# VectorE makes the low parts of all weight chunks in a one-layer decoder; GpSimd keeps the sums of the rotations, the gate product and the softmax totals

**Profiler page.** How to read it: one execution, slowest core, us unless ns; L and a number is a source line. 1 busy time by engine, 2 the same in 40 slices (tenths; PEclk the granted TensorE clock), 3 DMA queues, 4 the chain that set the end, 5 groups by cost and what they waited for, 6 DMA issues and landing times.

```text
span 499.0 us, 5180 instructions; the slowest of 8 cores (495.0 to 499.0 us)
## 1 busy us (share of the span) xinstructions
PE 442.5 (89%) x1992; PEld 325.4 (65%) x1992; DVE 374.8 (75%) x349; ACT 283.6 (57%) x290; POOL 236.7 (47%) x80
## 2 busy tenths in 40 slices
PE   4999999989989988968777999879699999799984
PEld 4777886757757666645556776657467776577763
DVE  2625645977997897998897878876957788956884
ACT  3533415478787764464634465746657777567750
POOL 0000140501281797779575567564535758536640
PEclk8999999998999999988999899989989999999998
DMA  7997005999999985964404274575969999998001
GB/s 184 292 282 295 40 0 176 273 331 340 348 333 320 306 304 182 331 238 175 171 0 168 85 253 141 197 253 194 336 231 321 336 338 338 350 351 320 1 0 34
DMA packets 18007, 114.42 MB, mean 229 GB/s; under 512 B 2206, under 2 KB 2634, under 8 KB 4798
## 3 DMA queue, kind: packets, MB, share of 16 engines
q1 hardware_dynamic: 17982, 114.08, 67.9%
HBM read 113.66 MB, written 0.41 MB: 229 GB/s over the span
## 4 chain that ended last, share of the span: by engine, by line
PE 53%; DVE 27%; issue 6%; ACT 5%; DMA 4%; POOL 4%; DVEq 0%; SPq 0%; ACTq 0%; POOLq 0%
PE PS L324 15%; PE PS L325 14%; PE PS L326 14%; DVE LO L296 9%; PE PS L1203 4%; DVE VAR L350 4%; DMA RAW<-weights_dram 3%; DVE EL L1086 2%; ACT HI L289 2%; DMA CR<-context_dram 2%; POOL T L466 2%; DVE MORE_LO L296 2%; DVE NM L1071 1%; POOL TOTAL L516 1%; DVE OF L1101 1%
## 5 line engine op out<-in xcount | busy, mean ns | idle before, releaser
L289 ACT ACTIVATE HI<-RAW 128x2048 fp32r<-128x2048 f32 x79 | 150.4, 1913 | 66.7 <-PE PS L326 43.5
L296 DVE TENSOR_TENSOR LO<-RAW,HI 128x2048 fp32r<-128x2048 f32 x58 | 162.0, 2809 | 32.1 <-ACT HI L289 32.1
L296 POOL TENSOR_TENSOR LO<-RAW,HI 128x2048 fp32r<-128x2048 f32 x18 | 101.7, 5656 | 107.0 <-ACT HI L289 107.0
L324 PE MATMUL PS<-HI,XH 128*100 128x512 f32 x264 | 108.3, 410 | 4.7 <-DVE LO L296 3.7
L325 PE MATMUL PS<-HI,XL 128*100 128x512 f32 x264 | 106.7, 404 | 0.0
L326 PE MATMUL PS<-LO,XH 128*100 128x512 f32 x212 | 85.5, 404 | 0.0
L296 POOL TENSOR_TENSOR MORE_LO<-MORE_RAW,HI 128x2048 fp32r<-128x2048 f32 x9 | 51.2, 5693 | 25.9 <-ACT HI L289 25.9
L324 PEld LDWEIGHTS PS<-HI,XH 128*100 128x100 f32 x264 | 44.9, 170 | 25.0 <-DVE LO L296 4.3
L325 PEld LDWEIGHTS PS<-HI,XL 128*100 128x100 f32 x264 | 45.0, 171 | 16.9
L289 ACT ACTIVATE HI<-MORE_RAW 128x2048 fp32r<-128x2048 f32 x24 | 46.1, 1922 | 16.5 <-PE PS L326 16.4
L296 DVE TENSOR_TENSOR MORE_LO<-MORE_RAW,HI 128x2048 fp32r<-128x2048 f32 x15 | 47.9, 3204 | 1.9 <-ACT HI L289 1.9
(11 more groups left out here) (165 smaller groups left out, 767.8 us busy)
## 6 DMA issues: line engine op xcount, KB each, us to landing
RAW<-weights_dram SPq DMA_DIRECT2D x79, 1024.0 KB, 7.9
MORE_RAW<-weights_dram SPq DMA_DIRECT2D x24, 1024.0 KB, 9.2
CR<-context_dram SPq DMA_DIRECT2D x8, 361.0 KB, 10.7
RAW<-weights_dram SPq DMA_DIRECT2D x4, 256.0 KB, 8.0
XT<-x_t_dram SPq DMA_DIRECT2D x1, 400.0 KB, 18.4
R<-x_dram SPq DMA_DIRECT2D x1, 400.0 KB
out_dram<-R SPq DMA_DIRECT2D x2, 200.0 KB
DECAY<-decay_dram SPq DMA_DIRECT2D x1, 312.5 KB
```

The costliest lines, as they stand in the source:

```text
L289: act.activation(c.HI[:, chunk % HI_N, :], raw, ACT.Copy).then_inc(c.w_hi, 1)
L296: eng.tensor_tensor(low, raw, c.HI[:, chunk % HI_N, :].bitcast(F32), ALU.subtract).then_inc(made, 1)
L324: pe.matmul(out, xh, wh, start=first, stop=False, skip_group_check=True)
```

**Timings so far.**

- time, median of 3 executions (lowest to highest): 501.59 us (500.11 to 502.66)
- span of the profiled execution, slowest core: 499.0 us (all cores 495.0 to 499.0)
- busy: TensorE, VectorE, ScalarE, GpSimd: 442.5, 374.8, 283.6, 236.7 us
- low parts on VectorE, 128x2048: into LO, into MORE_LO: 58 at 2.81 us, 15 at 3.20 us
- low parts on GpSimd, 128x2048: into LO, into MORE_LO: 18 at 5.66 us, 9 at 5.69 us
- sums of the retention's rotations on GpSimd, 100x512: 4 at 4.98 us
- softmax totals on GpSimd: 20 at 1.20 us
- chain that ended last, by engine: TensorE 53%, VectorE 27%, issue 6%, ScalarE 5%, DMA 4%, GpSimd 4%
- granted TensorE clock, mean of each die: 0.965 and 0.965

**Computes.**

```python
x = _layernorm(x + _L0_attn_ref(x, Wq, Wk, Wv, Wg, Wo, g_norm_weight))      # retention, 8 heads
x = _layernorm(x + _L0_xattn_ref(x, ctx, wq, wk, wv, wo, wk_ctx, wv_ctx, q_norm_w, k_norm_w))
x = _layernorm(x + _L0_ffn_ref(x, w_gate, w_up, w_down))
# x (8, 100, 1024); ctx (8, 722, 1024); FFN width 4096
# retention: rope(q), rope(k); scores = (q k^T) * decay; o = scores v
#   o = o * rsqrt(mean(o^2) + eps) * g_norm_weight * silu(g);  return o @ Wo
# cross attention: q, k rms-normed per head and rotated; k_full = [k_ctx, k]; v_full = [v_ctx, v]
#   probs = softmax(q k_full^T / sqrt(128) + mask);  return (probs v_full) @ wo
# FFN: (silu(x @ w_gate.T) * (x @ w_up.T)) @ w_down.T
```

**Change tried.**

`POOL_LO` and its semaphore are removed. VectorE makes every chunk's low part in the order of the chunks, those of the attention's output projection at two fixed places in each group, and ScalarE's places for the high parts of chunks 51 to 55 are set to fit. GpSimd keeps the rotations' sums (`rope`, `head_rope`), `gates`, the four tables and `totals`.

```diff
-POOL_LO = (5, 31, 33, 35, 37, 39, 41, 43, 47, 48, 49, 50, 52, 55, 57) + tuple(
-    range(C_FFN + 3, C_END, 3))
...
 def wait_lo(c, eng, chunk):
-    if chunk in POOL_LO:
-        eng.wait_ge(c.w_lo_pool, POOL_LO.index(chunk) + 1)
-    else:
-        eng.wait_ge(c.w_lo, chunk + CK - sum(x < chunk for x in POOL_LO))
+    eng.wait_ge(c.w_lo, chunk + CK)
...
-def vector_lo(c, dve, chunk):
-    if chunk not in POOL_LO:
-        split_lo(c, dve, chunk, c.w_lo)
+def vector_lo(c, dve, chunk):
+    wait_hi(c, dve, chunk)
+    raw, low = raw_and_low(c, chunk)
+    dve.tensor_tensor(low, raw, c.HI[:, chunk % HI_N, :].bitcast(F32),
+                      ALU.subtract).then_inc(c.w_lo, 1)
...
-HI_AT = ((C_AWO + 3, 1, 3), (C_AWO + 4, 2, 1), (C_AWO + 5, 2, 4), (C_AWO + 6, 3, 3))
-POOL_HALVES, VECTOR_AT = (2, 4), 3
+HI_AT = ((C_AWO + 3, 1, 3), (C_AWO + 4, 2, 1), (C_AWO + 5, 2, 4), (C_AWO + 6, 3, 1),
+         (C_AWO + 7, 3, 3))
+VECTOR_AT = ((2, 4), (2, 5), (2, 5), (2, 5))
...
# gpsimd_program
-        if step + 2 in POOL_LO:
-            low(step + 2)
...
-            if g < KV_N - 1 and b in POOL_HALVES:
-                split_lo_half(c, pool, C_AWO + (1, 2, 4)[g], POOL_HALVES.index(b), c.w_lo_pool)
-    low(39)
-    low(41)
-    head_rope(0)
-    low(43)
-    head_rope(1)
-    low(47)
-    low(48)
-    head_rope(2)
+    for e in range(3):
+        head_rope(e)
     for g in range(KV_N):
         totals(g)
         if g < 2:
             head_rope(3 + g)
-    for chunk in POOL_LO[POOL_LO.index(55):]:
-        low(chunk)
...
# scalar_program
-        if g == KV_N - 1:
-            split_hi(c, act, C_FFN - 1)
...
# vector_program
     for step in range(C_SELF, C_AWO):
-        if step < C_Q3:
+        if step + 2 < C_AWO:
             vector_lo(c, dve, step + 2)
...
     for g in range(KV_N):
         for b in range(KB):
             exponential_lo(KB * g + b)
...
-            if g >= 2 and b == VECTOR_AT:
-                vector_lo(c, dve, C_AWO + 2 * g - 1)
+            if b in VECTOR_AT[g]:
+                vector_lo(c, dve, C_AWO + 2 * g + VECTOR_AT[g].index(b))
...
-        else:
-            vector_lo(c, dve, C_AWO + 2 * g)
...
     vector_lo(c, dve, C_FFN)
     layernorm_vector(c, dve, 1, ())
+    vector_lo(c, dve, C_FFN + 1)
```

More of the change, by code:

```diff
@@ L178, in semaphores @@
     sem = lambda n: ctx.enter_context(nc.semaphore(n))
-    c.w_lo_pool = sem("w_lo_pool")
     c.w_hi, c.w_lo, c.chunk_used, c.consts_in = (
@@ L289, in split_hi @@
     act.activation(c.HI[:, chunk % HI_N, :], raw, ACT.Copy).then_inc(c.w_hi, 1)
-def split_lo(c, eng, chunk, made):
-    wait_hi(c, eng, chunk)
+def vector_lo(c, dve, chunk):
+    wait_hi(c, dve, chunk)
     raw, low = raw_and_low(c, chunk)
[L296 to L308, removed]
-def vector_lo(c, dve, chunk):
-    if chunk not in POOL_LO:
-        split_lo(c, dve, chunk, c.w_lo)
+    dve.tensor_tensor(low, raw, c.HI[:, chunk % HI_N, :].bitcast(F32),
+                      ALU.subtract).then_inc(c.w_lo, 1)
 def weight(c, chunk, k):
@@ L476, in gates @@
                            ALU.mult).then_inc(c.gate_made, 1)
-    def low(chunk):
-        split_lo(c, pool, chunk, c.w_lo_pool)
-    for step in range(C_RET - 1, C_SELF):
+    for step in range(C_RET, C_SELF):
         ended = RET_PANELS[(step - C_RET) // 2 - 1] if C_RET + 2 <= step <= C_RWO and \
```

**Outcome.** The edit saved 2.9% of the run time.

The kernel after takes 488.2 us (median) against 501.6 us before, a ratio of 0.971 with a 95% interval of 0.968 to 0.975. The median of 488.2 us includes two of six executions in a slower state with a lower granted clock on one die (501.5 and 519.6 us), which the ratio leaves out; the other four have a median of 487.2 us. In the profiled executions the slowest core goes from 499.0 to 487.0 us and the median core from 496.7 to 480.5 us.

The account below looks back on a forecast made before the run. The prediction took VectorE, partly held up by GpSimd's low parts, to bound 160 to 243 us, and TensorE to be 94% busy in FFN. 501.6 - 9 - 2 - 3 - 1 = 486.6 us, taken as 487.5, between 479 and 499.

Parts of the forecast that it names:

- The blocked scalings and stretched low parts: From 160 to 243 us: about 15 us back from four scalings, 12 from low parts, 18 us added; gain 9 us.
- largest single entry: Between 160 and 243 us: two VectorE low parts stretched beside GpSimd's, 12.37 us, would take 4.56 us.
- FFN: In FFN, TensorE is 94% busy, so hardly more than 1 us comes out.
- 3 us behind the second layernorm: After the second layernorm the first low parts are no longer stretched: a gain of 3 us.
- Attention: Five more low parts on VectorE (11 us), but totals freed from GpSimd's low parts and stretched operations shorter: gain 2 us.
- The way to the other side: Attention groups: two low parts ahead delay each by up to 4.6 us, ending at 505 us; slower by over 0.5%: 0.12.
- The sum: Whole kernel: 501.6 - 9 - 2 - 3 - 1 = 486.6 us, taken as 487.5 us.

**Why the prediction was right on the whole and wrong in two of its terms.**

The main cause of the measured outcome is that GpSimd's low parts kept VectorE from its own work. With VectorE making all low parts and GpSimd doing fifteen subtractions of 128x1024 beside it that nothing waited for, the kernel took 498.1 us against 488.2 us, and FFN 153.1 us against 141.2 us (152.8 us before the change); with fifteen fills of 2.68 us, which read nothing, FFN stayed at 141.2 us and the kernel took 486.2 us. The Trainium skill, page "SBUF — State Buffer", section "Who interferes with whom", says that a VectorE instruction with two SBUF inputs contends with a GpSimd instruction that reads SBUF, and not with one that only writes it. By that rule the subtractions cost time and the fills do not, and both runs agree. The second large cause is a loss: the order of VectorE's low parts in the last attention group cost about 4 us of what FFN and the first stretch gave.

- **The blocked scalings and stretched low parts (mechanism right, the size in part luck).** The prediction read that a 100x4 scaling took 4.15 and 4.78 us because GpSimd was subtracting, and took 9 us off between 160 and 243 us. After the change they take 0.17 and 0.55 us, and up to the first softmax shift 9.3 us are gained (0.8 up to the first layernorm, 8.5 behind it). With the eight low parts from chunk 31 to 47 put back on GpSimd, two scalings took 3.88 and 4.76 us again and 6.7 of the 8.5 us were lost. Its largest single entry was wrong, though: the pair of low parts that went from 12.37 to 4.48 us lay ahead of the first layernorm, where ScalarE's high parts and TensorE's pace took over, and brought at most the 0.8 us where 7.8 us were counted. Behind the layernorm it was the other way round: on one core (0) VectorE's busy time fell by 5.8 us (48.6 to 42.8) but the stretch by 9.3 us (55.7 to 46.4), with TensorE's mean granted clock up from 0.91 to 1.00. That 9 us were forecast and 9.3 measured is partly luck.
- **FFN (the term that was mis-sized).** The prediction took 3 us behind the second layernorm and "hardly more than 1 us" from FFN, because TensorE was 94% busy there. Measured are 11.6 us together. The 94% left 6% of a long stretch idle: on the slowest core TensorE was busy for 135.6 of 144 us in FFN before (344 to 488 us, mean granted clock 0.98), and for 131.3 of 132 us after (344 to 476 us, clock 1.00). So of the 12 us about 8 are idle time and 4 are busy time: after two pauses of 3.6 and 3.0 us the granted clock fell (to a mean of 0.79 from 432 to 440 us) and the same work took longer. Of 8.4 us idle TensorE spent 0.2 us on a low part of GpSimd and the rest on VectorE's operations, such as a low part that took 6.70 us because GpSimd was in one of its own. What the sum lacked was a count of the time in which the two engines exclude each other: before, 32 low parts of 2.28 us on VectorE and 16 of at least 4.63 us on GpSimd, 147 us out of 152.8 us. By the timelines of the slowest core one engine or the other had a low part open for 136 of the 144 us. TensorE by itself needs about 141 us for the stretch, as the time after shows, so both were near their limit, and TensorE had to stop for VectorE a few times. After, it is 48 x 2.29 = 110 us out of 141.2 us, and TensorE sets the pace. With FFN's low parts alone put back on GpSimd the stretch took 151.7 us and the kernel 498.4 us.
- **Attention (wrong in sign).** The prediction expected 2 us of gain because the softmax totals would no longer stand behind GpSimd's low parts. The stretch from the first shift to the second layernorm got 5.1 us longer, nearly all of it in the last group (16.4 to 23.3 us, less 2.4 us behind it). The totals now wait for VectorE's low parts instead of GpSimd's own: the 20 of them rose from 1.20 to 1.49 us on average. The way to the other side that the prediction named, low parts ahead of the exponentials' low parts, is what happened, in one group of four. Moving two of them to the end of that group, with all of them still on VectorE, took it to 18.9 us, and 18.5 us with ScalarE's high parts moved too; the kernel then took 481.2 us. So the order was at fault for the loss, not the engine. The forecast gain of 2 us did not come even so: with both moved the stretch from the first shift to the second layernorm took 93.4 us, against 92.8 us before. Part of the last group's 6.9 us is clock: from 300 to 332 us the eight cores' mean granted clocks were 0.95 to 1.00 before and 0.84 to 0.95 after.
- **The sum.** The sum took off 15 us and came to 486.6 us, and the forecast was 487.5 us; 488.2 us were measured. That is near because two errors cancel: FFN's 7.6 us too few and attention's 7.1 us too many. The stretches of the median core add up to 15.8 us, but the slowest core gains 12 us only, as the cores lie further apart after the change (476.7 to 487.0 us, before 495.0 to 499.0 us). Up to the first layernorm they lie 4.7 us apart (before the change 4.1 us). What is new is the stretch from there to the first shift, which takes 46.4 us on four cores and 48.0 to 49.6 us on the others, where before it took 55.6 to 55.9 us on all; the slowest core has the lowest mean granted clock (0.966, the others 0.974 to 0.986). What parts them stays open.

**What to carry to other kernels.**

Before work that reads SBUF is shared between VectorE and GpSimd, add up both engines' two-input operations in one stretch as if one engine ran them: here 147 of 152.8 us were full that way while VectorE's own necessary time was 73 us, and a low part cost 4.63 us on GpSimd where it cost 2.28 us on VectorE. A tiny operation of several microseconds whose end falls on the end of an operation of the other engine is the sign to look for. When work moves onto an engine that runs in order, place it where the fewest others wait behind it: two operations of 2.3 us at the wrong places of one attention group cost 4.4 us.

**What the runs showed of the hardware.**

A blocked operation can be tiny: a scaling of 100x4 took up to 4.78 us, and 0.17 us where nothing held it. That GpSimd's low parts hold it is shown, as it was held again when they were put back. It reads one tensor only, though, and whether GpSimd's reading or its writing holds it is not shown: the runs with subtractions and fills had no scaling beside them. Another operation with one input was not held: in the kernel before, the sum of squares `SS` of 100x512, just ahead of a scaling that took 2.46 us, took 0.67 us while GpSimd was subtracting. Nor were subtractions with one input in PSUM: two of `YL` took 1.05 us together while GpSimd was subtracting.

GpSimd can stand behind several VectorE operations in a row. The kernel after, VectorE's timeline and GpSimd's, around a rotation's sum:

```profile
141.58 6.68 DVE L287 TENSOR_TENSOR LO<-RAW,HI 128x2048 fp32r<-128x2048 f32 x3
148.18 1.04 DVE L969 TENSOR_TENSOR YL<-PS,YH 128x400 fp32r<-128x400 f32 x2
```
```profile
141.74 7.65 POOL L442 TENSOR_TENSOR T<-T 100x512 f32<-100x512 f32 x1 [0.19 <-DVE T L844]
```

The row of GpSimd ends at 149.39 us. Where nothing runs beside it, such a sum of 100x512 takes 1.29 us, so this one did its work from about 148.1 us on, when the third low part had ended and VectorE went on to an operation that reads PSUM. One sum of this kind took 9.85 us. They are the 5% that GpSimd has in the chain of waits; no run here moved them.
